# A new order of steps on four engines, more idle products and one more wait in a two-layer attention and expert kernel

## The edit

All four orders are rewritten from the first layer to the last down product. The idle products go from 56 in four places to 147 in twelve. ScalarE's and VectorE's lists lose late attention steps for which those engines had no instruction. `ctx_rows1` on TensorE, which writes two banks that the other half's probabilities use, gets one wait more.

```diff
--- before.py
+++ after.py
@@ -105,73 +105,74 @@
 
 
 PE_ORDER = """
-    set.idle/24/6 own.x_turn set.fold_w set.fold_bias own.fold set.context_kv set.idle/4/3 other.x_turn
-    set.query_keys other.fold own.n1_turn own.scores set.value_out other.n1_turn
-    set.ctx_turn other.scores set.idle/4/0 own.probs_turn own.ca other.probs_turn other.ca set.ctx_rows1 own.n2_turn own.lin1
-    set.ctx_turn1 own.lin2 other.n2_turn other.lin1 own.y_turn own.gate0 own.hidden/0 own.hidden/1 other.lin2 own.out/0
-    own.hidden/2 own.out/1 own.hidden/3 own.out/2 own.hidden/4 own.out/3 own.hidden/5 own.out/4 other.y_turn
-    own.hidden/6 own.out/5 other.gate0 own.hidden/7 own.out/6 other.hidden/0 own.out/7 other.hidden/1
-    other.out/0 other.hidden/2 other.out/1 other.hidden/3 other.out/2 own.lat_turn other.hidden/4
-    other.out/3 own.q_rows other.hidden/5 own.k_rows other.out/4 other.hidden/6 other.out/5 other.hidden/7
-    own.k_turn/0 own.k_turn/1 other.out/6 own.q_turn/0 own.q_turn/1 own.v_rows other.out/7 late.attn/0
-    late.attn/1 other.lat_turn late.attn/2 late.attn/3 other.k_rows late.attn/4 late.attn/5 other.v_rows
-    late.attn/6 other.k_turn/0 other.k_turn/1 late.attn/7 late.attn/8 late.attn/9 late.attn/10 late.attn/11
-    late.attn/12 late.attn/13 late.attn/14 late.attn/15 late.attn/16 late.attn/17 late.wo_first late.attn/18
-    late.wo set.idle/24/5 late.z_turn late.route late.gate_up/0 late.gate_up/1 late.gate_up/2 late.shared late.gate_up/3
-    late.gate_up/4 late.gate_up/5 late.gate_up/6
-    late.comb1_turn late.gate_up/7 late.weights/1 late.weights/2 late.down/1 late.weights/3
-    late.down/2 late.gate_up/8 late.weights/4 late.down/3 late.weights/5 late.down/4 late.gate_up/9 late.weights/6
-    late.down/5 late.weights/7 late.gate_up/10 late.down/6 late.weights/8 late.gate_up/11 late.down/7
-    late.weights/9 late.gate_up/12 late.down/8 late.weights/10 late.gate_up/13 late.down/9 late.weights/11
-    late.gate_up/14 late.down/10 late.weights/12 late.gate_up/15 late.down/11 late.weights/13 late.gate_up/16 late.down/12
-    late.weights/14 late.down/13 late.weights/15 late.down/14 late.weights/16 late.down/15 late.turn_back late.down/16
+    set.idle/26/0 set.fold_w set.fold_bias own.x_turn set.idle/3/1 own.fold set.context_kv set.idle/10/2
+    set.query_keys own.n1_turn other.x_turn set.value_out other.fold own.scores set.ctx_turn set.idle/11/1
+    other.n1_turn other.scores own.probs_turn own.ca set.idle/16/0 other.probs_turn own.n2_turn
+    set.ctx_rows1 other.ca own.lin1 own.lin2 other.n2_turn set.idle/30/6 set.ctx_turn1 other.lin1 own.y_turn
+    set.idle/5/2 own.gate0 other.lin2 own.hidden/0 set.idle/3/1 own.hidden/1 own.out/0 own.hidden/2
+    own.out/1 own.hidden/3 own.hidden/4 own.out/2 other.y_turn own.out/3 other.gate0 own.hidden/5
+    own.hidden/6 own.out/4 own.out/5 own.hidden/7 own.out/6 own.out/7 other.hidden/0 other.hidden/1
+    other.hidden/2 other.out/0 other.hidden/3 other.out/1 own.lat_turn other.hidden/4 other.hidden/5
+    other.out/2 other.out/3 own.q_rows own.k_rows other.hidden/6 other.hidden/7 other.out/4 other.out/5
+    own.k_turn/0 set.idle/4/2 own.k_turn/1 own.q_turn/0 own.q_turn/1 own.v_rows other.out/6 other.out/7
+    late.attn/0 late.attn/1 late.attn/2 other.lat_turn late.attn/3 other.k_rows late.attn/4 late.attn/5
+    other.v_rows late.attn/6 other.k_turn/0 other.k_turn/1 late.attn/7 late.attn/8 late.attn/9 late.attn/10
+    late.attn/11 late.attn/12 late.attn/13 late.attn/14 late.attn/15 late.attn/16 set.idle/1/1 late.attn/17
+    late.attn/18 late.wo_first late.wo set.idle/31/2 late.z_turn set.idle/7/2 late.route late.gate_up/0
+    late.gate_up/1 late.gate_up/2 late.shared late.gate_up/3 late.gate_up/4 late.comb1_turn late.gate_up/5
+    late.gate_up/6 late.weights/1 late.weights/2 late.gate_up/7 late.weights/3 late.gate_up/8 late.weights/4
+    late.weights/5 late.gate_up/9 late.weights/6 late.gate_up/10 late.weights/7 late.down/1 late.down/2
+    late.down/3 late.down/4 late.down/5 late.down/6 late.weights/8 late.weights/9 late.gate_up/11
+    late.weights/10 late.gate_up/12 late.gate_up/13 late.weights/11 late.weights/12 late.gate_up/14
+    late.gate_up/15 late.weights/13 late.down/7 late.down/8 late.down/9 late.weights/14 late.weights/15
+    late.gate_up/16 late.down/10 late.down/11 late.down/12 late.down/13 late.down/14 late.weights/16
+    late.down/15 late.turn_back late.down/16
 """
 
 ACT_ORDER = """
-    own.x_turn other.x_turn set.query_keys own.n1_turn own.scores other.n1_turn set.ctx_turn
-    other.scores own.probs_turn set.split/1 other.probs_turn set.ctx_rows1 own.n2_turn set.ctx_scaled own.lin1 set.split/4
-    set.split/5 set.split/2 other.n2_turn set.split/0 other.lin1 set.split/6 own.y_turn own.hidden/0
-    own.hidden/1 own.hidden/2 own.hidden/3 own.hidden/4 own.hidden/5 set.split/7 other.y_turn own.hidden/6
...
+    own.x_turn set.query_keys set.split/1 other.x_turn own.n1_turn set.ctx_turn own.scores other.n1_turn
+    own.probs_turn other.scores other.probs_turn own.n2_turn set.ctx_rows1 own.lin1 set.ctx_scaled
+    set.split/4 other.n2_turn set.split/5 set.split/2 set.split/0 own.y_turn set.split/6 other.lin1
+    own.hidden/0 own.hidden/1 own.hidden/2 own.hidden/3 other.y_turn own.hidden/4 set.split/7 own.hidden/5
+    own.hidden/6 own.hidden/7 set.split/8 other.hidden/0 set.split/3 other.hidden/1 other.hidden/2
...
 """
 
 POOL_ORDER = """
-    own.x_stats own.fold other.x_stats set.context_kv set.ctx_stats other.fold own.n1_norm set.value_out
-    other.n1_norm own.ca other.ca set.ctx_unit set.ctx_scaled set.split/1 set.split/4 set.split/5
-    set.split/2 own.lin2 own.n3_norm set.b2_parts set.split/0 set.split/6 other.lin2 other.n3_norm
-    set.split/7 set.split/8 own.moe_back set.split/3 own.q_rows own.k_norm other.moe_back
-    other.k_norm set.split/9 late.attn/9 set.split/10 set.split/11 set.split/12 late.wo late.no_norm late.score_low late.gate_up/0
+    own.x_stats other.n1_norm own.n1_norm set.context_kv own.fold other.x_stats set.ctx_stats other.fold
+    own.ca set.ctx_unit other.ca set.ctx_scaled own.lin2 set.split/1 set.split/4 own.n3_norm set.value_out
+    set.split/5 set.split/2 set.split/0 other.lin2 other.n3_norm set.split/6 set.split/7 set.split/8
+    set.b2_parts own.moe_back set.split/3 own.q_rows own.k_norm other.moe_back late.attn/9 other.k_norm
+    set.split/9 set.split/10 set.split/11 set.split/12 late.wo late.no_norm late.gate_up/0 late.score_low
     late.gate_up/1 late.gate_up/2 late.gate_up/3 late.gate_up/4 late.gate_up/5 late.gate_up/6
 """
 
 DVE_ORDER = """
     own.x_stats own.x_norm set.fold_w set.fold_bias own.fold set.context_kv other.x_stats own.n1_norm
-    other.x_norm set.bias_halves set.context_v set.ctx_stats other.fold own.scores set.value_out other.n1_norm
-    set.ctx_norm own.probs set.consts other.scores own.ca other.probs own.n2_norm
-    other.ca set.ctx_unit set.ctx_rows1 set.ctx_halves own.lin1 other.n2_norm own.lin2 set.ctx_turn1 own.n3_norm set.b2_parts
-    own.y_norm other.lin1 set.shift own.y_turn own.gate0 other.lin2 own.out/0 own.out/1 other.n3_norm
-    own.out/2 own.out/3 other.y_norm own.out/4 other.y_turn own.out/5 other.gate0 own.out/6 own.out/7
-    own.moe_back other.out/0 other.out/1 own.lat_norm other.out/2 own.lat_turn other.out/3 own.q_rows
...
+    other.x_norm set.context_v set.bias_halves set.ctx_stats other.fold set.ctx_norm own.scores
+    other.n1_norm set.value_out own.probs other.scores own.ca other.probs own.n2_norm set.ctx_unit
+    set.ctx_rows1 other.ca own.lin1 other.n2_norm own.lin2 set.consts set.ctx_halves own.n3_norm
+    set.ctx_turn1 own.y_norm other.lin1 set.b2_parts set.shift own.gate0 own.y_turn other.lin2 other.n3_norm
+    own.out/0 other.y_norm own.out/1 own.out/2 own.out/3 other.gate0 own.out/4 own.out/5 other.y_turn
+    own.out/6 own.out/7 own.moe_back own.lat_norm other.out/0 other.out/1 own.lat_turn other.out/2
...
 """
 
@@ -535,6 +536,7 @@
                     pe.wait_ge(ctx_feat, 1)
                     src = ctx_nT[:, :, :].rearrange("p j m -> p (j m)")
                     pe.wait_ge(qk_ready, 2)
+                    pe.wait_ge(attn0_act[OTHER], PT1_READY)
                     mm(bank(1, SA), src, W("Wk"), start=True, stop=True).then_inc(ctx1_psum, 1)
                     pe.wait_ge(vp_ready, 1)
                     mm(bank(1, SB_), src, W("Wv"), start=True, stop=True).then_inc(ctx1_psum, 1)
```

More of the change, by code:

```diff
@@ L128 @@
+    late.down/15 late.turn_back late.down/16
 """
 ACT_ORDER = """
-    own.x_turn other.x_turn set.query_keys own.n1_turn own.scores other.n1_turn set.ctx_turn
-    other.scores own.probs_turn set.split/1 other.probs_turn set.ctx_rows1 own.n2_turn set.ctx_scaled own.lin1 set.split/4
-    set.split/5 set.split/2 other.n2_turn set.split/0 other.lin1 set.split/6 own.y_turn own.hidden/0
-    own.hidden/1 own.hidden/2 own.hidden/3 own.hidden/4 own.hidden/5 set.split/7 other.y_turn own.hidden/6
```

(40 more changed lines are left out.)

## What the kernel has to compute

```python
x = x + L0_xattn(ln(x), ctx)     # self-attention masked to its diagonal, so only v @ out; ln; 8-head attention
                                 # (heads of 16) over the 32 context rows; ln; relu network 128-512-128; ln
x = x + L0_ffn(ln(x))            # 8 experts, top 2 by score: comb[n,e] * (relu(x @ w1[e] + b1) @ w2[e] + b2)
x = x + L1_xattn(ctx, ln(x))     # q from ln(x), k and v from 32 context rows and all 512 rows, 8 heads of 64,
                                 # q and k scaled to unit length, softmax, @ Wo, ln
x = x + L1_ffn(ln(x))            # 32 experts of 64, top 6 within 4 of 8 groups, silu(g) * u @ down, and a shared one
```

## Where the time went without the edit

| | before |
|---|---|
| time, median of 3 | 163.87 us (162.57 to 163.98) |
| profiled execution | 163.53 us |
| its span on the slowest core | 161.7 us |
| spans of the 8 cores | 157.5 to 161.7 us |
| TensorE busy | 129.4 us (80%), 845 products |
| VectorE busy | 86.3 us (53%) |
| ScalarE busy | 71.8 us (44%) |
| GpSimd busy | 60.2 us (37%) |
| granted TensorE clock, core 6 | 0.863 |

### Profiler output for the unedited kernel

One profiled execution on the slowest core, in us unless ns is written; L12 is line 12 of the kernel. 1 busy time (PEld: TensorE's weight loads), 2 busy tenths in 40 slices (PEclk: granted clock), 3 DMA queues, 4 the chain that ended last, 5 costly groups with the idle time before them and its releaser, 6 DMA issues.

```text
span 161.7 us, 2416 instructions; the slowest of 8 cores (157.5 to 161.7 us)
## 1 busy us (share of the span) xinstructions
PE 129.4 (80%) x845; PEld 102.6 (63%) x845; DVE 86.3 (53%) x284; ACT 71.8 (44%) x147; POOL 60.2 (37%) x83
## 2 busy tenths in 40 slices
PE   7765856398185779888694979999999949989993
PEld 5452634384084559777463857898998837757872
DVE  6363666524044790989679661812132548346762
ACT  3000213214235321366396848996774518632320
POOL 3112140105879590166463730198420114530000
PEclk9965569959857656999998799999999985899999
DMA  5996998000000000000000000000000000000001
GB/s 124 244 323 231 357 298 309 3 0 0 0 0 0 3 0 4 0 0 2 2 0 4 0 0 0 4 0 0 0 4 0 0 0 0 4 2 0 2 4 32
DMA packets 2239, 7.91 MB, mean 49 GB/s; under 512 B 561, under 2 KB 1249, under 8 KB 1842
## 3 DMA queue, kind: packets, MB, share of 16 engines
q1 hardware_dynamic: 1888, 7.64, 14.7%
q10 hardware_dynamic: 338, 0.10, 0.3%
HBM read 7.61 MB, written 0.13 MB: 48 GB/s over the span
## 4 chain that ended last, share of the span: by engine, by line
PE 51%; DVE 22%; POOL 10%; issue 6%; ACT 5%; DMA 3%; DVEq 0%; SPq 0%; POOLq 0%; ACTq 0%
PE PS L692 8%; PE PS L561 6%; PE PS L802 4%; PE PS L499 4%; PE PS L501 4%; PE PS L500 4%; DMA s_slab<-slab 3%; DVE s_X L1345 3%; DVE s_stat L1237 3%; POOL s_rstd L1058 3%; DVE s_nrm L1250 3%; PE PS L745 2%; PE PS L746 2%; PE PS L584 2%; PE PS L488 2%
## 5 line engine op out<-in xcount | busy, mean ns | idle before, releaser
L1058 POOL TENSOR_TENSOR s_rstd<-s_mv,s_mhalf 128x2 f32<-128x2 f32 x14 | 9.9, 707 | 43.3 <-DVE s_mv L1244 43.3
L953 ACT ACTIVATE s_pr<-PS,s_shift,s_rnk 128x256 f32<-128x256 f32 x32 | 16.2, 561 | 4.0 <-PE PS L746 4.0
L692 PEld LDWEIGHTS PS<-s_vt,s_pr 128*128 128x128 f32 x128 | 15.8, 192 | 1.0 <-issue 0.2
L692 PE MATMUL PS<-s_vt,s_pr 128*128 128x65 f32 x128 | 16.4, 271 | 0.0
L889 ACT ACTIVATE s_er<-PS,s_slab 128x256 f32<-128x256 f32 x16 | 7.5, 470 | 9.7 <-PE PS L501 9.7
L982 ACT ACTIVATE s_er<-PS 128x256 f32<-128x256 f32 x17 | 6.5, 384 | 11.4 <-PE PS L501 10.8
L1073 POOL TENSOR_TENSOR s_nnk<-s_ssk,s_mhalf 128x8 f32<-128x8 f32 x4 | 6.6, 1653 | 12.0 <-DVE s_ssk L1373 11.9
L1237 DVE BATCH_NORM_STATS2 s_stat<-PS 128x6 f32<-128x128 f32 x12 | 2.9, 284 | 14.9 <-PE PS L564 9.3
L499 PE MATMUL PS<-s_xh,s_gbuf 128*128 128x256 f16 x34 | 10.4, 306 | 0.0
L507 PE MATMUL PS<-s_still 128*128 128x256 f16 x56 | 9.5, 342 | 1.0 <-DVE s_still L1473 1.0
L500 PE MATMUL PS<-s_xl,s_gbuf 128*128 128x256 f16 x34 | 10.3, 303 | 0.0
(11 more groups left out here) (256 smaller groups left out, 340.0 us busy)
## 6 DMA issues: line engine op xcount, KB each, us to landing
s_gbuf<-slab SPq DMA_DIRECT2D x1, 2176.0 KB, 18.7
s_slab<-slab SPq DMA_DIRECT2D x1, 1360.0 KB, 21.9
s_slab<-slab SPq DMA_DIRECT2D x1, 1024.0 KB, 11.9
s_slab<-slab SPq DMA_DIRECT2D x1, 768.0 KB, 8.0
s_RW<-rows SPq DMA_DIRECT2D x1, 532.0 KB, 6.7
s_slab<-slab SPq DMA_DIRECT2D x1, 516.0 KB, 9.7
s_slab<-slab SPq DMA_DIRECT2D x1, 404.0 KB, 5.6
s_X<-x SPq DMA_DIRECT2D x2, 128.0 KB, 4.1
```

Source lines behind the costliest of these rows:

```text
L692: last = mm(PV[g][t][:, h % HG * DV:(h % HG + 1) * DV], both(pr[:, n % SLOTS, :], j)[:, tile(t)], vt[:, 2 * kp + j, h, :], start=False, st ...
L953: last = nc.scalar.activation(both(pr[:, k % SLOTS, :], j), both(SIM[SIM_BANK[k]], j), ACT.Exp, bias=shift[:, :], scale=rnk[:, hf, t, hd:h ...
L1058: g.tensor_tensor(rstd[:, s, :], mv[:, s, :, 1], mhalf[:, 0:NT], ALU.pow).then_inc(rstd_ready[s], 1)
```

## A guess before measuring

It took a chain hopping between engines as the bound, with GpSimd's chain binding the entry. Entry 5 us, clock 3 us and middle 0.5 us made 163.9 minus 8.5, about 155.5 us, range 151.5 to 160.5.

## Timing with the edit

Change in run time: -10.8%.

The changed kernel took 145.79 us (median of 4 runs, 145.43 to 146.10) against 163.92 us for the kernel before beside it (162.57 to 163.98): a ratio of 0.8918, with an interval of 0.8859 to 0.8976, or 18.1 us less. The profiled execution took 145.78 us, its span was 144.0 us, and the 8 cores lay between 142.0 and 144.0 us with mean granted clocks of 0.988 to 1.000 (core 6 had 0.863 before).

A forecast was written before the change was run, and what follows sets the result against it.

The forecast's parts named there:

- the direction: Whole kernel: faster by over 1% at chance 0.87, within 1% 0.08, slower by over 1% 0.05.
- what binds the entry: Before the first expert product: GpSimd's chain from 38.76 us, through four splits to w1's split ending at 58.94, binds.
- the entry: Stretch up to the first expert product: earlier own transpose, context keys and roots save 5 us.
- the 1 us of roots and gaps: In GpSimd's chain before the first expert product: it loses about 1 us of roots and idle gaps between steps.
- the middle: From 64 to 127 us, paced by VectorE sums, ScalarE exponentials and a full TensorE: reordering counts 0.5 us.
- the clock behind the last normalisation: After the last normalisation: idle products keep 2.4 GHz, doubling speed over 6 us; early and late clock together count 3 us.
- idle products in the way of ready work: On TensorE: 91 more idle products delay ready work by 10 us, giving about 167 us; slower by over 1%, chance 0.05.

## Review

### Why the prediction was right in its direction and too small

**The main cause of the 18.1 us.** It is the new order together with a clock that the order and the idle products hold up; no single part explains it. The new order with the old 56 idle products took 153.87 us, 9.9 less than the kernel before (163.78 beside it); the old order with all 147 took 159.63, about 4.2 less; both together 145.79, 18.1 less. So some 4 us need both. Two things in the order carry most. The entry to the expert products is 9.0 us earlier (58.9 to 49.9 us, median of the cores), and the other half's second feed-forward product now runs while TensorE waits for GpSimd's split of w1 instead of behind the first two expert products. With that one step of TensorE put back the changed kernel took 154.44 us in place of 145.79. A part of these 8.65 us, about 1.5 by estimate, is what VectorE's new list adds where the product comes late: with the old lists on all engines from the first expert product on, the stretch from there to the own latents took 21.0 us and not 22.5. It was not tried alone. None of these numbers may be added to another.

**Right: the direction, and what binds the entry.** The prediction had the GpSimd chain, from the root of the context keys (the second layer's keys from the context rows) over four splits to that of w1, as what lets the first expert product start. It takes 20.18 us before and 20.10 after on the slowest cores, so it starts earlier and stays as long as it was; the 1 us of roots and gaps between its steps that the prediction counted as a change did not show.

**Mis-sized: the entry, counted as 5 us.** It was 9.0. The start of the chain was to move by 3.5 us, 1.5 of them by putting the context keys ahead of the other half's attention product. It moved by 8.7 us (38.3 to 29.6). Part of that is the clock ahead of 38 us, which the prediction left out of this term: in the first 30 us the cores had 0.72 to 0.89 before and 0.94 to 1.00 after. The other half's attention product had 3.0 us in front of the context keys, at 1.2 GHz, and is behind them now. Its start and that of the context keys in the kernel before, on the slowest core:

```profile
33.11 0.64 PE L561 MATMUL PS<-s_slab,s_feat 128*128 128x128 f32 x2
...
36.09 1.24 PE L538 MATMUL PS<-s_slab,s_ctx_nT 128*128 128x512 f32 x2
```

With the new order and the old idle products the root came at 31.8 us, with the old order and the new idle products at 35.1: 6.5 us by order alone and 3.2 by idle products alone, which overlap a little.

**The step that failed: the middle, counted as 0.5 us for its reordering.** The prediction took everything from 64 us on as paced by busy engines and did not follow the other half's second feed-forward product across the first expert product. The stretch from the first expert product to the own latents fell by 5.9 us, from 20.2 to 14.3; with the new order and the old idle products it was 15.9, so 4.3 came with the order alone. VectorE had waited 3.82 us for this product's end, with its first expert sum 7.0 us behind the first expert product; now it is 2.0 us behind. That the entry and what follows it are separate terms of a sum failed too. New up to the first expert product and old from there on, the kernel took 154.99 us (8.8 less); old up to it and new from there on, 159.69 (4.1 less); both together made 18.1. In front of the first expert product the other half's product delays it by 3.7 us with the old entry (24.2 against 20.5 us from the context root), since TensorE came to it at 59.70, on the slowest core, with the split's end at 59.73. In the changed kernel it came to it 5.3 us ahead of that end. With the new order and the old idle products it ran at 1.2 GHz up to 53 us on the slowest core, and the first expert product started 1.5 us behind the split's end there; the stretch took 22.9 us, and 20.3 with the added ones. That is one place where the order needs the clock.

**Wrong in its place: the clock behind the last normalisation, read as 6 us at half speed.** That row, 134 to 136 us at a clock of 0.50, showed the slowest core only. Five of the eight cores had a clock of 1.00 there before and took 28.9 to 29.0 us from the last transpose to the end, two with a shorter fall 29.0 and 29.1, and the core of the row 30.3: the clock was worth about 1.3 us, on one core. The stretch still lost 1.9 us (29.0 to 27.1), and 27.3 were measured with the new order and the old idle products: most of the gain there came with the order. Which of its moved steps brings it was not tried. Taking back the idle products behind the first two expert products, with the order left, cost 1.8 us in all and 0.4 in that stretch.

**The rival that did not come: idle products in the way of ready work.** The prediction gave them up to 10 us. In the new order the stretch from the context root to the first expert product has 30 and 5 of them and is no longer than before (20.3 against 20.5). TensorE had that time to give, because the stretch ends with GpSimd. An idle product costs 0.11 us at full clock and 0.21 at half by start to start, where the prediction had 0.15; other products of 256 columns cost the same. The Trainium skill, "TensorE: Matmul & The Clock Gate", under "Wait — 56ns, not 53.3ns?", gives the columns over 1.2 GHz for a cold array and over 2.4 GHz plus 2.5 ns for a warm one; for 256 columns that is 213 and 109 ns by estimate, and the rows agree (0.21 and 0.11 in the kernel with the one step put back).

### What to carry to other kernels

Where an engine waits for another's long chain, look for a product of the other stream that fits the wait, and check that the engine gets to it early enough, at the clock it will have. The same move cost 3.7 us ahead of the first expert product with the old entry, and with the new one it was worth up to 8.65 us. When one engine's step is put back to price it, look at what the other engines' lists expect of it: VectorE's new list made that price larger. Test two changes of order together as well as apart: here 8.8 and 4.1 made 18.1. Read the clock on every core before pricing it, because the slowest core's low stretch may be its own.

### What the runs showed of the hardware that was not expected

One gap was followed by others. With the one step put back, the granted clock was 0.50 behind a gap of 4.01 us on TensorE, and the product that VectorE waited for took 0.6 us longer than in the changed kernel; further gaps of 1.64 and 1.58 us came before clocks of 0.71 (62 to 64 us) and 0.50 (64 to 66). Whether the second fall would have come without the first was not tried. Added idle products did little where they did not stand in the wait itself: in the old order with 147 of them, 30 ran up to 42.07 us, TensorE then stood idle for 2.39 and 3.84 us ahead of 48.81 and 54.62, and the clock was 0.50 from 56 to 60 us.

Two kinds of VectorE steps ran on until a GpSimd step beside them ended. The same step on 128 x 16 elements took 0.17 us in one place, and 1.59 us beside the split of w1. Two timelines, of the kernel with the one step put back and of the changed one:

```profile
47.93 2.12 POOL L1051 TENSOR_TENSOR s_halves<-s_slab,s_halves 128x1024 f16<-128x1024 f32 x1
...
48.49 1.59 DVE L1337 SCALAR_TENSOR_TENSOR s_comb<-s_hit,s_rt 128x16 f32<-128x16 f32 x1
```

```profile
47.82 1.04 POOL L1053 TENSOR_SCALAR s_slab<-s_slab 128x1024 f32<-128x1024 f32 x1
...
48.26 0.63 DVE L1340 SCALAR_TENSOR_TENSOR s_comb<-s_hit,s_rt 128x16 f32<-128x16 f32 x1
...
58.14 0.17 DVE L1340 SCALAR_TENSOR_TENSOR s_comb<-s_hit,s_rt 128x16 f32<-128x16 f32 x1
```

48.49 plus 1.59 is 50.08, and GpSimd's 47.93 plus 2.12 is 50.05; in the changed kernel 48.89 stands beside 48.86. At 58.14 GpSimd was between two steps, and this one took 0.17 us. A normalisation of the kernel with the step put back stretched too: its two steps took 1.98 us from 60.73 on, to 62.71, where GpSimd's split (61.48 plus 1.15) ended at 62.63; the same two took 0.99 us in the changed kernel. Statistics that VectorE reads from PSUM did not stretch: 0.50 us for two at 49.78 in the changed kernel, beside the split that ran from 48.95 to 51.33, and 0.50 for two at 56.77 in the other, with no GpSimd step beside the first. The Trainium skill, "SBUF — State Buffer", under "SBUF: two separate sides", calls the port pair that VectorE and GpSimd share an exclusive lock, held for the whole instruction by whichever starts first, a GpSimd step or, against a GpSimd step that reads SBUF, a VectorE step with two SBUF inputs. The ends agree for the step with two inputs (50.08 and 50.05 us).
